# First cross attention: two of 13 chunks of score maxima joined with two others by a difference, a relu and one VectorE instruction

## The chip, the core and the metric

The kernel runs on one core of a Trainium2 chip. The metric is the device time of one launch in microseconds, the median of several runs. The core has a matrix engine (TensorE, PE in the profile), a vector engine (VectorE, DVE), an engine for functions of one element (ScalarE, ACT), a programmable one (GpSimd, POOL) and a queue that issues transfers (SyncE, SP). Each works through its own list of instructions in order, and they wait for one another on semaphores. Matrix products land in PSUM, which is divided into banks; the other data lie in SBUF, most of them in large arenas that are used again by later stages.

## What is computed

Two layers with two residual parts each: a cross attention of 1024 rows to a context of 6404 rows, a mixture of small experts, a block of self attention with another cross attention, and a quantised feed-forward part. The change touches the first cross attention alone:

```python
q = split_heads(query @ Wq.T + bq)           # 16 heads of 8, 1024 rows
k = split_heads(key @ Wk.T + bk)             # 6404 rows of context
v = split_heads(value @ Wv.T + bv)
attn = jnp.einsum('bhsd,bhtd->bhst', q, k) / jnp.sqrt(jnp.float32(Hd))
attn = jax.nn.softmax(attn, axis=-1)
out = jnp.einsum('bhst,bhtd->bhsd', attn, v)  # then @ Wo.T + bo
```

The softmax takes the exponential of each score less the maximum of its row. So for each head and each of the 1024 query rows the maximum over all 6404 scores is wanted before the exponentials of that row can be made.

## The kernel before

The scores of the first cross attention are made twice. Once they are made with query rows on the partitions, only to take the maximum over the keys; then, with the maximum already added to the queries as a further row of the operand (the "shift"), with the keys on the partitions, to be exponentiated and multiplied with the values.

The work is cut into 8 blocks (`NB0`): four heads by 512 query rows. For the second pass a block is 51 steps, one per 128 keys (`kt`). In a step TensorE makes the scores of two pairs of heads (`scores0(n, hp)`, into the two halves of `ps_s`), ScalarE exponentiates each half, 1024 elements a partition (`exp0`, L1307), and TensorE multiplies them with the values into `ps_o` (`pv0`). In the trace these are the matmuls `ps_s<-arena_b,arena_a` and `ps_o<-probs,arena_d` or `ps_o<-arena_b,arena_d`. A half of `ps_s` is filled again when its exponential is done (`p0_exp`).

During a block's 51 steps the maxima of the next block are taken. A block has 4 tiles of 128 query rows, 4 heads, and 13 chunks of 494 keys: 208 chunks. They are grouped into events (`EVENTS0`): in turn one of two chunks, into the two banks of `ps_m`, and one of one chunk, into `ps_t`. For an event TensorE makes the scores (`max_event0`, the matmuls `ps_m<-arena_a,arena_b` and `ps_t<-arena_a,arena_b`), and VectorE reduces them to one number per row and chunk (L954 for two, L956 for one). There are two places (`MBUF0 = 2`): event e is not made before event e - 2 is reduced (`m0_free`). At the end of a tile a small reduction (L944) takes the maximum over its 13 chunks. Behind a block's last tile four matmuls turn these maxima ("shift") and VectorE adds them to the queries (L952); only then may the block's first scores be made.

The order of all this on TensorE is fixed when the program is built. `max_due0` gives each event a due time in steps, spread evenly over the block with a lead of 2.5 steps; at three points in each step (after the first pair's scores, after the second's, after the product with the values) the events that are due by then are put out.

All matmuls go through one helper, so they stand at one line (L420) in the profile. SyncE loads the context again for the second layer (`c_nat`, into the arena that held the context's transpose) once the first layer's projections are done (`item_mm`).

## Times and profile before

| | us |
|---|---|
| median of 3 runs | 3587.29 |
| lowest and highest | 3575.12, 3593.75 |
| the profiled execution's own time | 3575.97 |
| its span, first to last instruction | 3574.2 |
| busy over the span: TensorE, VectorE, ScalarE, GpSimd | 3211.0, 2737.0, 1937.3, 1630.2 |
| in block 388.3 to 516.6 us: TensorE, VectorE, ScalarE | 112.1, 122.6, 99.2 |
| in the last block, 1104 to 1220 us: TensorE, VectorE, ScalarE | 101.3, 57.8, 102.5 |

The shares over the whole span are a mean over stages that differ; the stage of the change is read from its own stretches. A busy time is the time in which at least one instruction ran; the profile models the ends of matmuls, so a long busy time of TensorE is not yet full work. TensorE's granted clock is 1.00 in the blocks concerned, the upper of its two levels (2.4 GHz).

### The profile page before, as it was taken

The page shows a single profiled execution, that of the slowest core. Times are in us where ns is not written, and L with a number is a line of the kernel's source. Part 1 is how long each engine was busy: PE and PEld are TensorE (multiplying, and loading weights), DVE is VectorE, ACT ScalarE, POOL GpSimd, SP SyncE. Part 2 cuts the span into 40 slices and gives each one's busy share as a digit, 9 for nine tenths or more (in the row PEclk, how much of TensorE's full clock was granted, in tenths as well). Part 3 has the DMA queues.
Part 4 walks back from the last instruction along what each step waited for, and adds up shares of the span by engine and source line. Part 5 has one row for each costly group of instructions (what it writes and reads, how often), then busy time and mean ns, then how long its engine had stood idle before and what let it go on. Part 6 is the DMA issues. An engine that isn't in the chain of part 4 may idle for free.

```text
span 3574.2 us, 54265 instructions
## 1 busy us (share of the span) xinstructions
PE 3211.0 (90%) x21028; PEld 1031.0 (29%) x21028; DVE 2737.0 (77%) x3420; ACT 1937.3 (54%) x2235; POOL 1630.2 (46%) x1055
## 2 busy tenths in 40 slices
PE   7978888888888889986899999999999999999993
PEld 3311111111111353333233333333333333333332
DVE  5689999999996547766777877777777777777636
ACT  4567777777778745442444444444444444444441
POOL 4300000000000205782667777777777777777770
PEclk9889999999999989998999999999999999999996
DMA  1010000000000000000000000000000000000000
GB/s 60 1 39 1 1 1 1 1 1 1 1 1 1 23 14 1 0 0 12 1 1 1 1 1 1 1 1 1 1 1 1 1 1 1 1 1 1 1 1 6
DMA packets 8047, 16.72 MB, mean 5 GB/s; under 512 B 994, under 2 KB 4323, under 8 KB 7683
## 3 DMA queue, kind: packets, MB, share of 16 engines
q1 hardware_dynamic: 7810, 13.49, 1.2%
q8 instruction: 158, 2.59, 0.3%
q14 instruction: 79, 0.64, 0.1%
HBM read 12.97 MB, written 0.52 MB: 4 GB/s over the span
## 4 chain that ended last, share of the span: by engine, by line
PE 72%; DVE 19%; issue 4%; ACT 2%; POOL 1%; DMA 0%; SPq 0%; DVEq 0%; POOLq 0%; ACTq 0%
PE ps_o L420 30%; PE ps_s L420 26%; PE ps_m L420 12%; DVE mpart L954 6%; DVE arena_a L1118 5%; PE ps_t L420 4%; DVE mpart L956 3%; DVE mx L1050 1%; ACT probs L1307 1%; ACT arena_b L1307 1%; DVE ps_t L1140 1%; DVE recip L1155 1%; DVE arena_b L1042 0%; POOL arena_d L1563 0%; DMA arena_c<-in_ctx_t 0%
## 5 line engine op out<-in xcount | busy, mean ns | idle before, releaser
L1118 DVE TENSOR_REDUCE arena_a<-ps_m 128x2 f32<-128x988 f32 x798 | 943.2, 1182 | 355.9 <-PE ps_m L420 352.9
L1457 ACT ACTIVATE probs<-ps_s 128x1024 f32<-128x1024 f32 x408 | 404.7, 1022 | 609.5 <-PE ps_s L420 609.5
L954 DVE TENSOR_REDUCE mpart<-ps_m 128x2 f32<-128x988 f32 x551 | 650.2, 1180 | 57.4 <-PE ps_m L420 33.1
L420 PE MATMUL ps_s<-arena_b,arena_c 64*128 64x512 f16 x4896 | 671.0, 377 | 0.0
L1457 ACT ACTIVATE arena_a<-ps_s 128x1024 f32<-128x1024 f32 x408 | 404.7, 1021 | 314.1 <-PE ps_s L420 314.1
L1307 ACT ACTIVATE probs<-ps_s 128x1024 f32<-128x1024 f32 x408 | 401.6, 1022 | 150.8 <-PE ps_s L420 149.5
L1307 ACT ACTIVATE arena_b<-ps_s 128x1024 f32<-128x1024 f32 x408 | 399.9, 1021 | 84.5 <-PE ps_s L420 83.2
L1528 POOL MEMSET shift_rows<- 128x512 f16 x1 | 0.5, 525 | 914.3 <-DVE arena_b L952 914.3
L420 PE MATMUL ps_o<-probs,arena_a 128*64 128x512 f32 x1632 | 409.1, 608 | 0.0
L956 DVE TENSOR_REDUCE mpart<-ps_t 128x1 f32<-128x494 f32 x553 | 368.7, 667 | 51.4 <-PE ps_m L420 17.8
L420 PE MATMUL ps_o<-arena_a 128*64 128x512 f32 x1632 | 401.4, 600 | 0.0
L1594 POOL TENSOR_TENSOR arena_a<-arena_a,probs 128x1024 f32<-128x1024 f32 x128 | 302.0, 2360 | 195.8 <-ACT probs L1457 194.5
L1592 POOL TENSOR_TENSOR arena_a<-arena_a,probs 128x512 f32<-128x512 f32 x264 | 336.4, 1274 | 101.0 <-ACT probs L1457 80.5
L1592 POOL TENSOR_TENSOR arena_a<-arena_a 128x512 f32<-128x512 f32 x264 | 335.1, 1269 | 81.2 <-ACT arena_a L1457 59.9
L420 PE MATMUL ps_o<-probs,arena_d 128*9 128x512 f32 (+3 forms) x2016 | 366.0, 577 | 1.7 <-ACT arena_d L1405 1.5
L420 PE MATMUL ps_m<-arena_c,arena_b 64*128 64x494 f16 x1596 | 303.5, 377 | 45.2 <-DVE arena_a L1118 44.4
L420 PE MATMUL ps_s<-arena_b,arena_a 32*128 32x512 f16 x1632 | 323.2, 388 | 15.7 <-ACT arena_b L1307 6.7
L420 PEld LDWEIGHTS ps_s<-arena_b,arena_c 64*128 64x128 f16 x4896 | 238.8, 94 | 278.3 <-issue 1.3
L420 PE MATMUL ps_m<-arena_a,arena_b 32*128 32x494 f16 x1111 | 221.5, 387 | 108.5 <-DVE mpart L954 107.3
L420 PE MATMUL ps_s<-arena_a,k_one 64*128 64x512 f16 x1632 | 310.3, 377 | 0.8 <-issue 0.8
L1594 POOL TENSOR_TENSOR arena_a<-arena_a 128x1024 f32<-128x1024 f32 x128 | 301.1, 2352 | 19.9 <-ACT arena_a L1457 1.9
L420 PE MATMUL ps_o<-arena_b,arena_d 128*9 128x512 f32 x1632 | 290.2, 606 | 0.5 <-ACT arena_b L1307 0.5
(251 smaller groups left out, 3397.2 us busy)
## 6 DMA issues: line engine op xcount, KB each, us to landing
arena_c<-in_ctx_t SPq DMA_DIRECT2D x4, 816.0 KB, 8.3
arena_e<-in_wq_s SPq DMA_DIRECT2D x1, 1024.0 KB, 4.8
arena_d<-in_qw SPq DMA_DIRECT2D x1, 576.0 KB, 4.9
x<-in_x SPq DMA_DIRECT2D x1, 512.0 KB, 4.2
arena_e<-in_wff SPq DMA_DIRECT2D x1, 512.0 KB, 5.7
arena_d<-in_wo_s SPq DMA_DIRECT2D x1, 512.0 KB, 4.1
arena_d<-in_wq_c SPq DMA_DIRECT2D x1, 512.0 KB, 3.2
arena_d<-in_wo_c SPq DMA_DIRECT2D x1, 512.0 KB, 4.1
```

The costliest lines, as they stand in the source:

```text
L420: return pe.matmul(o, l, r, start=start, stop=stop, skip_group_check=True)
L954: dve.tensor_reduce(mpart0[:, b % 2, i:i + 2], max_pair0, AX.X, ALU.max).then_inc(sem("m0_free"), 1)
L956: dve.tensor_reduce(mpart0[:, b % 2, i:i + 1], bank[:, 0:MW], AX.X, ALU.max).then_inc(sem("m0_free"), 1)
L1050: dve.tensor_reduce(mx[:, at:at + 1], mslot(n)[:, 0:w], AX.X, ALU.max).then_inc(sem("sm_red"), 1)
L1118: dve.tensor_reduce(mpart1[:, h % 2, 2 * p:2 * p + 2], pair1(e)[:, :, 0:MW], AX.X, ALU.max).then_inc(sem("m1_free"), 1)
L1140: dve.tensor_tensor(ps_t[:, :], ps_t[:, :], half, ALU.add).then_inc(sem("c_add_v"), 1)
L1155: dve.reciprocal(recip[:, s], s_raw[:, s]).then_inc(sem("c_recip"), 1)
L1307: act.activation(probs0[2 * (n % 3) + hp], ps_s[:, hp, :], ACT.Exp).then_inc(sem("p0_exp"), 1)
L1457: act.activation(probs1[n % NSLOT1], ps_s[:, n % 2, :], ACT.Exp).then_inc(sem("p1_exp"), 1)
L1528: pool.memset(shift_rows[:, :], 0.0).then_inc(sem("shift_zero"), 1)
L1592: last = pool.tensor_tensor(acc[:, HALF:], acc[:, HALF:], p[:, HALF:], ALU.add)
L1594: last = pool.tensor_tensor(acc, acc, p, ALU.add)
```

## The change

For blocks 1 to 7 the chunks 11 and 12 of each tile (a) are joined with chunks 9 and 10 (b): the maximum of a and b, element by element, is b + max(a - b, 0). Four steps make it.

- GpSimd makes `q0n`, the negated queries of blocks 1 to 7 (seven instructions of 512 elements), before the first block.
- TensorE makes a - b in one accumulation, q with the keys of a and then -q with the keys of b, for two heads at a time, into a half of `ps_s` (`differences0`: four matmuls of 494 columns). Both halves together are a "copy" slot. Eight copy slots are put between the steps of a block (`SEQ0`, 59 slots in place of 51), each with two fills of `ps_s` and no product with the values.
- ScalarE takes the relu of the half into SBUF (`over_part0`, 988 elements a partition), in the ring of the exponentials.
- TensorE makes chunk b as an event of one chunk ("fold"), and VectorE adds the relu's result and takes the maximum in one `tensor_tensor_reduce`, whose maximum a second row reads out. It waits for the relu (`p0_exp`).

A tile has 36 plain chunks and 8 folds now, where it had 52 chunks; the folds take places of the events of one chunk. Due times are counted in slots. The first block's maxima are taken as before. The four buffers of the relu lie in the arena that `c_nat` is loaded into, so that this load now waits for the last event (`m0_free`) and not for the projections.

```diff
+COPIES0 = [(b, t, jp) for b in range(1, NB0) for t in range(4) for jp in range(2)]
+PLAIN0 = NCH - 4
...
+        for t in range(4):
+            plain = [(c, j) for c in range(PLAIN0 if b else NCH) for j in range(4)]
+            folds = [(PLAIN0 + hp, 2 * jp + f) for jp in range(2) for hp in range(2) for f in range(2)] if b else []
+            singles = 0
+            while plain or folds:
+                if len(events) % 2 == 0 and len(plain) >= 2:
+                    events.append(("max", b, t, [plain.pop(0), plain.pop(0)]))
+                elif folds and (singles >= 6 or not plain):
+                    events.append(("fold", b, t, [folds.pop(0)]))
+                    singles += 1
+                else:
+                    events.append(("max", b, t, [plain.pop(0)]))
+                    singles += 1
+                if b and len(events) == ends[-1] + 1:
+                    events.append(("shift", b - 1, 0, []))
         ends.append(len(events))
...
+def sequence0():
+
+    seq = []
+    for b in range(NB0):
+        for kt in range(KT):
+            seq.append(("kt", b * KT + kt))
+            for c in range(8 * b, min(8 * b + 8, len(COPIES0))):
+                _, t, jp = COPIES0[c]
+                if (122 * t + 40 * jp) // 10 + 2 == kt:
+                    seq.append(("copy", c))
+    return seq
...
+        q0n = view(arena_b, 5120, [(NB0 - 1) * HALF], F16)
+        over0 = [view(arena_c, 2 * MW * i, [2, MW]) for i in range(4)]
...
-            load(c_nat, a["ctx"].rearrange("(t p) d -> p t d", p=P), "ctx1_in", [("item_mm", len(ITEMS0))])
+            load(c_nat, a["ctx"].rearrange("(t p) d -> p t d", p=P), "ctx1_in", [("m0_free", len(EVENTS0))])
...
+                    for n, (c, j) in enumerate(chunks):
                         r, g = slice(32 * j, 32 * j + 32), b // 2
-                        q = g * T + b % 2 * HALF + t * P
+                        q = g * T + b % 2 * HALF + tile * P
                         last = mm(bank[n][:, 0:MW], q0[r, q:q + P], k0[r, g * CTXP + MAT[c]:g * CTXP + MAT[c] + MW])
                 last.then_inc(sem("m0_mm"), 1)
...
+            def differences0(n, hp):
+
+                b, t, jp = COPIES0[n]
+                g, c = b // 2, PLAIN0 + hp
+                if t == 0:
+                    pe.wait_ge(sem("q0_neg"), b)
+                q = g * T + b % 2 * HALF + t * P
+                qn = (b - 1) * HALF + t * P
+                for f in range(2):
+                    r = slice(32 * (2 * jp + f), 32 * (2 * jp + f) + 32)
+                    mm(pair_s[hp][:, f, 0:MW], q0[r, q:q + P], k0[r, g * CTXP + MAT[c + 2]:g * CTXP + MAT[c + 2] + MW], True, False)
+                for f in range(2):
+                    r = slice(32 * (2 * jp + f), 32 * (2 * jp + f) + 32)
+                    last = mm(pair_s[hp][:, f, 0:MW], q0n[r, qn:qn + P], k0[r, g * CTXP + MAT[c]:g * CTXP + MAT[c] + MW], False, True)
+                last.then_inc(sem("s0_mm"), 1)
+
+            def fill0(at, hp):
+
+                kind, n = SEQ0[at]
+                if at:
+                    pe.wait_ge(sem("p0_exp"), 2 * at + hp - 1)
+                if kind == "kt":
+                    scores0(n, hp)
+                else:
+                    differences0(n, hp)
...
+            fill0(0, 0)
+            fill0(0, 1)
+            for s, (kind, n) in enumerate(SEQ0):
+                if s + 1 < len(SEQ0):
+                    fill0(s + 1, 0)
+                    max_events_due(s + 0.25)
+                    fill0(s + 1, 1)
+                    max_events_due(s + 0.5)
+                if kind == "copy":
+                    max_events_due(s + 1)
+                    continue
                 pv0(n)
-                max_events_due(n + 1)
+                max_events_due(s + 1)
...
+                    c, j = chunks[0]
+                    at = t * 4 * NCH + 4 * c + j
+                    to = mpart0[:, b % 2, at:at + len(chunks)]
+                    if kind == "fold":
+                        n, hp = COPIES0.index((b, t, j // 2)), c - PLAIN0
+                        dve.wait_ge(sem("p0_exp"), 2 * COPY_AT0[n] + hp + 1)
+                        over = over0[2 * (n % 2) + hp][:, j % 2, :]
+                        dve.tensor_tensor_reduce(over, bank[:, 0:MW], over, 1.0, LOWEST, ALU.add, ALU.max, to)\
+                            .then_inc(sem("m0_free"), 1)
+                    elif len(chunks) == 2:
...
+            def over_part0(n, hp):
+
+                act.wait_ge(sem("s0_mm"), 2 * COPY_AT0[n] + hp + 1)
+                if n >= 2:
+                    act.wait_ge(sem("m0_free"), FOLDED0[n - 2] + 1)
+                act.activation(over0[2 * (n % 2) + hp], pair_s[hp][:, :, 0:MW], ACT.Relu).then_inc(sem("p0_exp"), 1)
...
-            for n in range(KTS0):
+            for kind, n in SEQ0:
+                if kind == "copy":
+                    over_part0(n, 0)
+                    over_part0(n, 1)
+                    continue
...
+            for b in range(1, NB0):
+                q = q0[:, (b // 2) * T + b % 2 * HALF:(b // 2) * T + (b % 2 + 1) * HALF]
+                pool.tensor_scalar(q0n[:, (b - 1) * HALF:b * HALF], q, -1.0, None, ALU.mult).then_inc(sem("q0_neg"), 1)
```

TensorE in the second block's steps, before. `ps_t` and `ps_m` are events, `ps_s` scores, `ps_o` the product with the values:

```order
L420 MATMUL ps_t<-arena_a,arena_b 128x494
L420 MATMUL ps_m<-arena_a,arena_b 128x494 x2
L420 MATMUL ps_s<-arena_b,arena_a 128x512 x4
L420 MATMUL ps_t<-arena_a,arena_b 128x494
L420 MATMUL ps_o<-arena_b,arena_d 9x512 x4
L420 MATMUL ps_m<-arena_a,arena_b 128x494 x2
L420 MATMUL ps_s<-arena_b,arena_a 128x512 x2
L420 MATMUL ps_t<-arena_a,arena_b 128x494
L420 MATMUL ps_s<-arena_b,arena_a 128x512 x2
L420 MATMUL ps_m<-arena_a,arena_b 128x494 x2
L420 MATMUL ps_o<-probs,arena_d 9x512 x4
```

Between the two products with the values stand three events, and two score fills of two matmuls each.

The same engine at about the same place now, with one copy slot's fills (`ps_s<-arena_a,arena_b`, 494 columns, four matmuls each):

```order
L469 MATMUL ps_s<-arena_b,arena_a 128x512 x2
L469 MATMUL ps_o<-probs,arena_d 9x512 x2
L469 MATMUL ps_o<-arena_b,arena_d 9x512 x2
L469 MATMUL ps_t<-arena_a,arena_b 128x494
L469 MATMUL ps_s<-arena_b,arena_a 128x512 x2
L469 MATMUL ps_m<-arena_a,arena_b 128x494 x2
L469 MATMUL ps_s<-arena_b,arena_a 128x512 x2
L469 MATMUL ps_o<-arena_b,arena_d 9x512 x4
L469 MATMUL ps_t<-arena_a,arena_b 128x494
L469 MATMUL ps_s<-arena_a,arena_b 128x494 x4
```

Between products stand two events, one on each side of a score fill; the fills with differences take the place of score fills.

The same engine a few slots on, in block 2's first tile, where the fifth fold of a tile (the `ps_t` row) stands:

```order
L469 MATMUL ps_o<-probs,arena_d 9x512 x2
L469 MATMUL ps_o<-arena_b,arena_d 9x512 x2
L469 MATMUL ps_t<-arena_a,arena_b 128x494
L469 MATMUL ps_s<-arena_a,arena_b 128x494 x4
L469 MATMUL ps_m<-arena_a,arena_b 128x494 x2
L469 MATMUL ps_s<-arena_a,arena_b 128x494 x4
L469 MATMUL ps_o<-arena_b,arena_d 9x512 x4
```

This fold is made one place ahead of the differences (the first row of 494 columns x4) whose relu it is added to.

VectorE at the end of a tile before:

```order
L954 TENSOR_REDUCE mpart<-ps_m 128x2
L956 TENSOR_REDUCE mpart<-ps_t 128x1
L944 TENSOR_REDUCE shift_rows<-mpart 128x4
L954 TENSOR_REDUCE mpart<-ps_m 128x2
L956 TENSOR_REDUCE mpart<-ps_t 128x1
```

And now, at a tile's first folds; the two rows of L1035 are one `tensor_tensor_reduce`:

```order
L1040 TENSOR_REDUCE mpart<-ps_t 128x1
L1038 TENSOR_REDUCE mpart<-ps_m 128x2
L1035 ISA arena_c,mpart<-ps_t,arena_c 128x494
L1035 ISA mpart 128x1
L1038 TENSOR_REDUCE mpart<-ps_m 128x2
```

The fold stands where an event of one chunk stood, and has a second row, the readout.

## Rows read from the trace of the kernel before

**Rows 1.** the page's first line, of the profiled execution

```profile
span 3574.2 us, 54265 instructions
```

**Rows 2.** busy time by stretch: stretch us, its length, each engine's busy us, clock

```profile
388.30:516.60 128.30, 112.08 (x833) 22.97 (x832) 122.60 (x147) 99.18 (x104) 0.00 (x0) 1.00 0.00 1
1104.00:1220.00 116.00, 101.26 (x676) 19.82 (x676) 57.78 (x171) 102.48 (x111) 3.84 (x3) 0.96 0.00 1
1108.00:1170.00 62.00, 54.69 (x365) 10.38 (x362) 30.15 (x24) 55.08 (x60) 0.00 (x0) 0.99 0.00 1
```

**Rows 3.** groups by line: VectorE's reductions of the maxima, its two-input TENSOR_TENSOR

```profile
L954 DVE TENSOR_REDUCE mpart<-ps_m 128x2 f32<-128x988 f32 x551 | 650.2, 1180 | 57.4 <-PE ps_m L420 33.1 <-PE ps_t L420 14.3
L956 DVE TENSOR_REDUCE mpart<-ps_t 128x1 f32<-128x494 f32 x553 | 368.7, 667 | 51.4 <-PE ps_m L420 17.8 <-PE ps_t L420 16.0
L1140 DVE TENSOR_TENSOR ps_t<-ps_t,probs 128x512 f32<-128x512 f32 x256 | 176.7, 690 | 42.8 <-ACT probs L1457 42.5
```

**Rows 4.** the chain of waits from 640 to 650 us: start us, us, what

```profile
641.07 0.33 PE ps_m L420 x2
641.42 1.20 DVE mpart L954
642.67 0.38 PE ps_m L420 x2
643.05 0.98 PE ps_o L420 x8
```

**Rows 5.** instructions in order of time, 700 to 706 us, TensorE only here

```profile
700.35 0.60 PE L420 MATMUL ps_o<-probs,arena_d 128*9 128x512 f32 x2
701.33 0.38 PE L420 MATMUL ps_t<-arena_a,arena_b 32*128 32x494 f16 x1
701.72 0.38 PE L420 MATMUL ps_m<-arena_a,arena_b 32*128 32x494 f16 x2
702.24 1.04 PE L420 MATMUL ps_o<-arena_b,arena_d 128*9 128x512 f32 x8
703.22 0.38 PE L420 MATMUL ps_t<-arena_a,arena_b 32*128 32x494 f16 x1
703.57 0.38 PE L420 MATMUL ps_m<-arena_a,arena_b 32*128 32x494 f16 x2
704.37 0.38 PE L420 MATMUL ps_t<-arena_a,arena_b 32*128 32x494 f16 x1
704.67 1.04 PE L420 MATMUL ps_o<-probs,arena_d 128*9 128x512 f32 x8
```

**Rows 6.** VectorE in order of time, 650 to 659 us

```profile
650.35 1.18 DVE L954 TENSOR_REDUCE mpart<-ps_m 128x2 f32<-128x988 f32 x1
651.45 0.67 DVE L956 TENSOR_REDUCE mpart<-ps_t 128x1 f32<-128x494 f32 x1
652.04 1.18 DVE L954 TENSOR_REDUCE mpart<-ps_m 128x2 f32<-128x988 f32 x1
...
658.52 0.24 DVE L944 TENSOR_REDUCE shift_rows<-mpart 128x4 f16<-128x52 f32 x1
658.67 0.66 DVE L956 TENSOR_REDUCE mpart<-ps_t 128x1 f32<-128x494 f32 x1
```

**Rows 7.** ScalarE in order of time, 1102 to 1120 us

```profile
1105.83 1.94 ACT L1307 ACTIVATE arena_b<-ps_s 128x1024 f32<-128x1024 f32 x2 [2.16 <-PE ps_s L420]
...
1114.26 2.91 ACT L1307 ACTIVATE probs<-ps_s 128x1024 f32<-128x1024 f32 x3
1117.07 2.85 ACT L1307 ACTIVATE arena_b<-ps_s 128x1024 f32<-128x1024 f32 x3
```

**Rows 8.** GpSimd at 190 us; a DMA issue; VectorE's last division

```profile
189.71 1.16 POOL L1524 TENSOR_SCALAR arena_a<-zeros,cols 128x124 f16<-128x124 f16 x2
...
arena_c<-in_ctx SPq DMA_DIRECT2D x1, 0.5 KB, 14.1
...
1163.97 3.36 DVE L969 RECIPROCAL recip<-ps_m 128x512 f32<-128x512 f32 x1 [2.53 <-PE ps_m L420]
```

More of the change, by code:

```diff
@@ L47 @@
 MASKED = -1e30
+LOWEST = -3e38
 ROUND = 1.5 * 2.0 ** 23
@@ L89, with max_due0 @@
 SHIFT_AT0 = {b: e for e, (kind, b, _, _) in enumerate(EVENTS0) if kind == "shift"}
-ITEMS_TO0 = [sum(n for _, _, _, n in EVENTS0[ENDS0[0]:e]) for e in range(len(EVENTS0))]
-LEAD0 = 2.5
-def max_due0(e):
-    s = ITEMS_TO0[e] / (PER0 + 1)
-    return KT * s * (1 - LEAD0 / KT) if s < 1 else KT * s - LEAD0
+FOLDED0 = {}
+TILE_END0 = {}
+for e, (kind, b, t, chunks) in enumerate(EVENTS0):
+    if kind != "shift":
+        TILE_END0[b, t] = e
+    if kind == "fold":
+        FOLDED0[COPIES0.index((b, t, chunks[0][1] // 2))] = e
+def sequence0():
[8 more added lines that the diff above has]
+    return seq
+SEQ0 = sequence0()
+KT_AT0 = {n: s for s, (kind, n) in enumerate(SEQ0) if kind == "kt"}
+COPY_AT0 = {n: s for s, (kind, n) in enumerate(SEQ0) if kind == "copy"}
+SEQ_PER0 = KT + 8
+LEAD0 = 2.5
+def max_due0():
+    due = []
+    for e, (kind, b, _, chunks) in enumerate(EVENTS0):
+        if kind == "shift":
+            due.append(due[-1] if b < NB0 - 1 else SEQ_PER0 * b - LEAD0)
+            continue
+        first = e == 0 or EVENTS0[e - 1][0] != "shift" and EVENTS0[e - 1][1] < b
+        made = 0 if first else made + n
+        n = len(chunks)
+        start, end = SEQ_PER0 * (b - 1) - (LEAD0 if b > 1 else 0), SEQ_PER0 * b - LEAD0
+        due.append(start + (end - start) * made / (4 * 4 * (NCH - 2 * (b > 0)) + 1))
+    return due
 CHUNKS_S = [(t, c0, min(HALF, P * (t + 1) - c0)) for t in range(NT) for c0 in range(0, P * (t + 1), HALF)]
@@ L462, in max_event0 @@
             def max_event0(e):
-                kind, b, at, items = EVENTS0[e]
+                kind, b, tile, chunks = EVENTS0[e]
                 if e >= MBUF0:
@@ L528, in _ @@
             issued = ENDS0[0]
-            due = [max_due0(e) for e in range(len(EVENTS0))]
+            due = max_due0()
             def max_events_due(at):
@@ L938, in final0 @@
             def final0(e):
-                _, b, i, _ = EVENTS0[e]
-                t = i // (4 * NCH)
+                _, b, t, _ = EVENTS0[e]
+                at = t * 4 * NCH
                 dve.wait_ge(sem("m0_free"), e + 1)
-                part = mpart0[:, b % 2, t * 4 * NCH:(t + 1) * 4 * NCH].rearrange("p (c j) -> p j c", j=4)
+                part = mpart0[:, b % 2, at:at + 4 * (NCH - 2 * (b > 0))].rearrange("p (c j) -> p j c", j=4)
                 dve.tensor_reduce(rows4[:, t, :, ROW_SHIFT0], part, AX.X, ALU.max, negate=True).then_inc(sem("m0_final"), 1)
             whole = None
-            for e, (kind, b, i, items) in enumerate(EVENTS0):
+            for e, (kind, b, t, chunks) in enumerate(EVENTS0):
                 dve.wait_ge(sem("m0_mm"), e + 1)
@@ L959, in _ @@
                     whole = None
-                if kind == "max" and (i + items) % (4 * NCH) == 0:
+                if kind != "shift" and TILE_END0[b, t] == e:
                     whole = e
-                if whole is not None and b == NB0 - 1 and i + items == PER0:
+                if whole is not None and b == NB0 - 1 and t == 3:
                     final0(whole)
```

38 lines of the change are left out of this document (10 added, 28 removed).

## The prediction

> **What bounds the kernel now.** I read the stretches first. The change touches only the first cross attention, which is over at 1220 of the 3574.2 us [rows 1]. In the stretch 388.3 to 516.6 us, one of its blocks, VectorE is busy 122.6 of 128.3 us, TensorE 112.1 and ScalarE 99.2 [rows 2]. In the last block, 1104 to 1220 us, there are no maxima left to take and ScalarE leads with 102.5 of 116 us. So while maxima are taken for the next block, something around VectorE sets the pace, 128.3 us per block, and seven blocks run so.
>
> The groups by line say what VectorE does there: reductions of two chunks (1.18 us) and of one (0.667 us) in turn [rows 3]. It also idles 57.4 and 51.4 us ahead of them, waiting for TensorE. VectorE is not simply full.
>
> The chain of waits shows the loop. A chunk's matmul takes 0.33 us, its reduction 1.20, the next matmul into the same PSUM bank starts only then and takes 0.38, and behind it on TensorE's queue stands the product with the values, 0.98 us [rows 4]. With the hand-over gaps that is one turn from 641.07 to 644.03, 2.96 us. The order of time shows why [rows 5]. Between the products at 700.35 and 702.24 stand two chunk matmul groups ("events"), and the interval is 1.89 us. Between 702.24 and 704.67 stand three, and the third (704.37, bank ps_t) has to wait until the first (703.22, the same bank) is reduced: 2.43 us. Where the doubled event is the one that is waited for, it is the 2.96 us of the chain. There are two banks, so a third event between two products always pays a reduction.
>
> The order of instructions tells how often that happens: in two blocks of before, 68 of the 102 intervals hold three events, 30 hold two, 4 hold four. With 2.70 us (the mean of 2.43 and 2.96), 1.89, and 3.51 for four (one more step of 0.81), this gives (183.6 + 56.7 + 14.0) / 2 = 127.2 us a block. Measured are 128.3, so about 1.1 us is left for the turn of a block, where ScalarE is seen to idle 2.16 us [rows 7]. The loop by rows explains the stage.
>
> **The change, part by part.** *Fewer items.* A block has 208 chunk reductions before; afterwards 144 plain chunks and 32 folds, 176. By the order, 59 slots take the place of 51 steps (eight copy slots are added), with 119 events of maxima in them: two per slot, of 3 items together. Intervals with three events fall from 34 a block to 2. In 33 intervals stand two events. Eight intervals hold a fill with differences, also with two events, and each is followed by one with two score fills and four events, which is two slots in one interval. The third event with its wait is what goes; what is late next is the question.
>
> *ScalarE.* Per slot it has two instructions. Back to back they start every 0.93 us (1114.26 to 1117.07 for three) [rows 7], so a slot needs 1.86 us. The two relu instructions of a copy slot read 988 elements instead of 1024; I cost them as exponentials. ScalarE's need per block is 59 x 1.86 = 110 us, against 51 x 1.86 = 95 before.
>
> *TensorE.* With two events the interval is 1.89 us in the trace [rows 5]. There ScalarE's pace and TensorE's own work coincide, so its own work is at most that. In a copy slot the product with the values is missing (0.98 us) and two differences of four matmuls stand in place of two score fills of two. Even at 0.38 us for each extra pair that adds 0.76, less than goes. The copy slots cost TensorE nothing beyond ScalarE's 1.86.
>
> *VectorE.* A doubled reduction starts 1.10 us before the single one behind it (650.35 to 651.45), a single one 0.59 before the next (651.45 to 652.04) [rows 6]. A slot with a plain single needs 1.69 us. The fold is not in this trace; it adds PSUM and SBUF, keeps the maximum, and then reads it out in a second instruction. The two-input TENSOR_TENSOR of 512 elements, also one input from PSUM and fp32, takes 0.690 [rows 3], hardly more than the plain reduction of 494 with 0.667. For the readout I bound from 0 to 0.15 us, the step from the small reduction of the tile's end to the next instruction (658.52 to 658.67) [rows 6], and take 0.15. That gives 0.59 + 0.15 = 0.74 us per fold and 1.84 per slot with a fold, just under ScalarE's 1.86. As the fold's upper bound I take the step of the doubled reduction, 1.10, plus 0.15 = 1.25 (half rate, a rival below).
>
> *The slot.* ScalarE 1.86, VectorE 1.69 to 1.84, TensorE at most 1.89: all three lie together, and TensorE works in order. I take 1.90 us, with 1.87 and 2.00 as its ends. 59 x 1.90 = 112.1 us.
>
> *Three small costs.* Two intervals with three events: 2 x 0.81 = 1.6. One early fold: in blocks 2 to 7 the first fold of a tile's second half stands one place before the differences that it needs, so VectorE waits for a fill (0.38) and a relu (1.02), 1.4 us, with TensorE soon held behind it. The turn of a block stays 1.1. The block comes to 112.1 + 1.6 + 1.4 + 1.1 = 116.2 us.
>
> *What hides the rest.* GpSimd negates seven slices of q, 512 elements each, right after its last padding at 191 us. At 0.6 us per 124 elements, half of the two in 1.16 [rows 8], one costs at most 2.4 us. TensorE asks for the first in the third slot of the first block, after two slots of 1.9 us and the filling of the pipe; one that comes late would delay that block by those 2.4 us, once. The load of the context for the second layer moves from the end of the projections to behind the last maximum, and SP holds the later weights behind it. It needs 14.1 us and its reader on VectorE comes after the last division (1163.97 + 3.36) [rows 8]. The maxima end near 1104 - 7 x 12 = 1020 us and the divisions near 1084, so some 60 us of cover stand against 14.1; without cover the price would be those 14. The last block is unchanged.
>
> *The sum.* 128.3 - 116.2 = 12.1 us a block, seven blocks: 85 us off. The profiled execution took 3575.97 us (span 3574.2), which gives 3491. The median of the runs, 3587.29, lies 11 above it; 85 off the median is 3502. I forecast 3500.
>
> **The rivals.** *A: ScalarE, TensorE and VectorE do not reach 1.90.* Balanced engines with two buffers each lose time to one another. From 1108 to 1170 us, where TensorE also made the row sums, ScalarE ran 60 instructions in 62 us, one in 1.03 [rows 2]; a slot of 2.07 us gives 122.1 + 4.1 = 126.2 us a block, a gain of 2 and a time near 3573. Against it: the longer instructions for row sums (on TensorE) are what broke that stretch, and none is in the blocks changed. I expect at most half of this.
>
> *B: the fold runs at half rate and VectorE stays the bound: slower.* At 1.25 us a fold, a slot with one takes 1.10 + 1.25 = 2.35. 32 x 2.35 + 27 x 1.90 + 4.1 = 130.6 us a block, 2.3 more than before: 16 us lost, 3603 from the median. It decides against the change from 1.18 us per fold on (32 x 2.28 + 51.3 + 4.1 = 128.3). For it speaks that no row has such an instruction. Against it speaks that two fp32 inputs, one of them in PSUM, run at full rate in the 256 TENSOR_TENSOR instructions [rows 3]. The Trainium skill, page "Vector Engine (DVE) Microarchitecture Reference", section "Points that are easy to get wrong", has a rule on this side: a scalar-tensor-tensor with two SBUF sources wider than bf16 runs at half throughput, as no read port is left for the accumulator. One of the fold's two sources lies in PSUM, so I hold the rule not to apply; no run so far shows it.
>
> *C: the copies delay the folds.* If each of the 32 folds waited, say, 0.3 us for its relu, as VectorE has about 0.06 us to spare per slot, 32 x 0.24 = 8 us a block would go and the time would be 3556. Against it: a tile's first differences stand in the order before or beside its first fold, with a product of 0.98 us between, about as long as the relu; only the early fold named above is short of that.
>
> **How the numbers follow.** The forecast (slot 1.87 to 1.97) 0.60, A 0.18 (half of it still more than 18 us faster), B 0.10, C 0.12. Its own range: at 1.87 and a free readout 114.4 us a block, 97 off; at 2.00 the block takes 122.1 and 43 go. From either base that is 3478 to 3544. For 8 in 10 I add most of A and C and leave B and the rest of A out: 3465 to 3572. About 0.5% (18 us) is what a measurement can tell from no change. Faster: 0.60 + 0.09 + 0.10 = 0.79; within it 0.11 (the rest of A and C); slower 0.10.
>
> **What would show it.** After the change the interval between products should be near 1.9 us almost everywhere, ScalarE busy over 95% of a block and VectorE's idle time no longer put down to three events. The fold's two rows should add to about 0.8 us; over 1.2 would make me wrong and B right. A block should take 114 to 119 us and the last maximum should fall near 1020 us. From there to the end nothing should change.

## The result and the profile after

The changed kernel takes 3543.78 us in the median (3542.47 to 3548.19, four runs), the kernel before, in runs beside it, 3582.89 (3575.12 to 3593.75): a ratio of 0.9887, 95% interval 0.9863 to 0.9911. It is faster, by 39 us where 85 had been worked out. The time lies inside the range; the effect is a little under half of its forecast size.

The page's first line and the stretches after: the first changed block that is undisturbed at its edges, then five blocks together, from the second turn (VectorE's add of the shift) to the seventh. Columns as in [rows 2].

```profile
span 3546.4 us, 55275 instructions
```

```profile
354.30:475.40 121.10, 111.12 (x853) 22.88 (x851) 104.42 (x156) 111.33 (x119) 0.00 (x0) 0.97 0.00 1
354.30:959.80 605.50, 556.37 (x4289) 116.28 (x4291) 522.60 (x780) 560.07 (x595) 0.00 (x0) 0.98 0.00 1
```

A block takes 121.1 us, not 128.3 [rows 2] and not 116.2. VectorE fell from 122.6 to 104.4 us of a block; ScalarE rose from 99.2 to 112.0 (560.07 / 5) and now leads, with TensorE at 111.3 (556.37 / 5) close behind. The granted clock of these stretches, 1.00 in [rows 2], reads 0.97 and 0.98.

The turns give the blocks' length best. The rows of the line that adds the shift, in the kernel before and in the changed one: count, duration, start of the first and the last.

```profile
L952 DVE TENSOR_TENSOR arena_b<-ps_t,arena_b x7: 692/692/693, 201.5 to 978.1; 128x512 f16<-128x512 f32 x7
L952 DVE TENSOR_TENSOR arena_b<-ps_m,arena_b x1: 692/692/692, 1104.4 to 1104.4; 128x512 f16<-128x512 f32 x1
```

```profile
L1026 DVE TENSOR_TENSOR arena_b<-ps_m,arena_b x6: 690/692/692, 354.3 to 959.8; 128x512 f16<-128x512 f32 x6
L1026 DVE TENSOR_TENSOR arena_b<-ps_t,arena_b x2: 691/692/692, 230.3 to 1079.7; 128x512 f16<-128x512 f32 x2
```

Seven blocks lie between the first and the last turn: 902.9 us before, 129.0 each, and 849.4 after, 121.3 each. From the last turn to the end nothing changed: 2469.8 us before (3574.2 - 1104.4), 2466.7 after. But the first turn comes at 230.3 us instead of 201.5, in a stretch whose instructions the change did not touch. Of the 53.5 us that the blocks save, these two profiled executions show only 27.8 in the span (3574.2 to 3546.4).

The new VectorE rows beside those of [rows 3]:

```profile
L1038 DVE TENSOR_REDUCE mpart<-ps_m 128x2 f32<-128x988 f32 x468 | 552.8, 1181 | 89.7 <-PE ps_m L469 61.5 <-PE ps_t L469 26.5
L1040 DVE TENSOR_REDUCE mpart<-ps_t 128x1 f32<-128x494 f32 x264 | 176.2, 668 | 61.9 <-PE ps_m L469 30.9 <-PE ps_t L469 25.8
L1035 DVE CUSTOM_DVE_ANT_0 arena_c<-ps_t,arena_c 128x494 f32<-128x494 f32 x224 | 149.7, 668 | 49.5 <-PE ps_t L469 25.2 <-ACT arena_c L1391 10.6 <-PE ps_m L469 9.3
L1035 DVE DVE_READ_ACCUMULATOR2_ANT mpart<- 128x1 f32 x224 | 18.6, 83 | 0.0
L1391 ACT ACTIVATE arena_c<-ps_s 128x988 f32<-128x988 f32 x112 | 105.2, 992 | 11.7 <-PE ps_s L469 11.1
```

A fold is 0.668 us and its readout 0.083, 0.75 together. The forecast 0.74 was a step, from one start to the next, and the step is shorter. VectorE in order of time, 366 to 372 us:

```profile
368.76 0.66 DVE L1035 CUSTOM_DVE_ANT_0 arena_c<-ps_t,arena_c 128x494 f32<-128x494 f32 x1
369.35 0.08 DVE L1035 DVE_READ_ACCUMULATOR2_ANT mpart<- 128x1 f32 x1
369.35 1.18 DVE L1038 TENSOR_REDUCE mpart<-ps_m 128x2 f32<-128x988 f32 x1
```

The readout and the next reduction start at the same time, 0.59 us after the fold (0.60 in the median of this trace's folds that another instruction follows at once). Of the folds' idle time 10.6 us are put down to the relu.

TensorE in order of time, 375 to 383 us; between the first product with the values and the next lies a copy's slot:

```profile
375.65 1.04 PE L469 MATMUL ps_o<-probs,arena_d 128*9 128x512 f32 x8
377.22 0.38 PE L469 MATMUL ps_t<-arena_a,arena_b 32*128 32x494 f16 x1 [0.53 <-ACT arena_c L1391]
...
378.32 0.38 PE L469 MATMUL ps_m<-arena_a,arena_b 32*128 32x494 f16 x2 [0.71 <-DVE mpart L1038]
...
378.90 0.38 PE L469 MATMUL ps_t<-arena_a,arena_b 32*128 32x494 f16 x1
...
380.00 0.38 PE L469 MATMUL ps_m<-arena_a,arena_b 32*128 32x494 f16 x2 [0.71 <-DVE mpart L1038]
...
380.35 0.60 PE L469 MATMUL ps_o<-probs,arena_d 128*9 128x512 f32 x2
...
381.33 0.38 PE L469 MATMUL ps_t<-arena_a,arena_b 32*128 32x494 f16 x1
...
381.69 0.38 PE L469 MATMUL ps_m<-arena_a,arena_b 32*128 32x494 f16 x2
...
382.21 1.05 PE L469 MATMUL ps_o<-arena_b,arena_d 128*9 128x512 f32 x8
```

In an ordinary slot (380.35 to 382.21) two events stand between the products and the interval is 1.86 us: the third event of [rows 5] is gone. In the interval with a copy's slot (375.65 to 380.35) TensorE has two slots' events, 4.70 us, and idles 0.53, 0.71 and 0.71 of them. In this one VectorE waits 1.88 us, until 376.48, for the relu of the block's early fold; the block's other seven intervals of this kind take 3.74 to 3.99 us, where two slots at 1.90 had been forecast.

**Where ScalarE waits.** ScalarE in order of time, 393 to 408 us, and under it the stretches of 2 us around its waits:

```profile
393.51 1.88 ACT L1391 ACTIVATE arena_c<-ps_s 128x988 f32<-128x988 f32 x2
395.46 2.85 ACT L1398 ACTIVATE probs<-ps_s 128x1024 f32<-128x1024 f32 x3
398.19 1.04 ACT L1398 ACTIVATE arena_b<-ps_s 128x1024 f32<-128x1024 f32 x1
400.20 1.94 ACT L1398 ACTIVATE arena_b<-ps_s 128x1024 f32<-128x1024 f32 x2 [0.97 <-PE ps_s L469]
402.68 1.94 ACT L1398 ACTIVATE probs<-ps_s 128x1024 f32<-128x1024 f32 x2 [0.54 <-PE ps_s L469]
404.50 1.89 ACT L1391 ACTIVATE arena_c<-ps_s 128x988 f32<-128x988 f32 x2
406.80 1.02 ACT L1398 ACTIVATE probs<-ps_s 128x1024 f32<-128x1024 f32 x1 [0.41 <-PE ps_s L469]
```

```profile
394.00:396.00 2.00, 1.83 (x17) 0.41 (x15) 1.64 (x2) 1.93 (x3) 0.00 (x0) 1.00 0.00 0
396.00:398.00 2.00, 1.52 (x11) 0.49 (x15) 2.00 (x4) 2.00 (x3) 0.00 (x0) 1.00 0.00 0
398.00:400.00 2.00, 2.00 (x15) 0.38 (x7) 1.09 (x2) 1.23 (x2) 0.00 (x0) 0.57 0.00 0
400.00:402.00 2.00, 2.00 (x11) 0.13 (x8) 1.63 (x3) 1.80 (x2) 0.00 (x0) 0.57 0.00 0
402.00:404.00 2.00, 2.00 (x24) 0.52 (x20) 1.54 (x3) 1.46 (x3) 0.00 (x0) 1.00 0.00 0
```

Behind a copy's relus (393.51) TensorE is busy only 1.52 of 2 us; then its clock falls to the lower level (1.2 GHz) for 3.4 us, and ScalarE waits 0.97 + 0.54 + 0.41 us for scores. Cut into windows of 10 us, the five blocks after hold ten that read below 1.00, before three (338.1 to 978.1 us). Twice the shortfall of the clock, summed over the windows, is the time at the lower level: 26.8 us after, 9.4 before; a second profile of each shows 23.8 and 3.4 (the expectations below put 3 to 6 for before). It is called the half-clock time below, and is always that of five blocks from the second turn to the seventh.

The falls stand at other places, too. In the kernel before each of those in the five blocks begins within 1 us of a block's turn, as here, with the turn at 593.9:

```profile
592.00:594.00 2.00, 1.44 (x16) 0.47 (x10) 1.25 (x3) 0.05 (x1) 0.00 (x0) 0.84 0.00 0
594.00:596.00 2.00, 2.00 (x14) 0.13 (x8) 1.68 (x2) 1.56 (x2) 0.00 (x0) 0.50 0.03 8
```

In the changed kernel seven begin in the five blocks, each 3 to 5 us after the start of a copy's second relu; two more profiles of it show seven each, again all behind a copy.

### The profile page after: what moved, and what is told of

Same layout as the page of the kernel before. It is cut to its first block, busy times and chain, and to the rows that moved or that the text cites. A ratio compares the mean times of both kernels' runs of the same rounds, so it can differ in the third digit from the quotient of the medians.

```text
span 3546.4 us, 55275 instructions
## 1 busy us (share of the span) xinstructions
PE 3240.5 (91%) x21252; PEld 1049.8 (30%) x21252; DVE 2615.8 (74%) x3503; ACT 2028.5 (57%) x2347; POOL 1641.1 (46%) x1062
## 4 chain that ended last, share of the span: by engine, by line
PE 74%; DVE 14%; issue 6%; ACT 5%; POOL 1%; DMA 0%; SPq 0%; DVEq 0%; ACTq 0%; POOLq 0%
PE ps_o L469 30%; PE ps_s L469 29%; PE ps_m L469 11%; DVE arena_a L1202 5%; PE ps_t L469 3%; DVE mpart L1038 2%; ACT probs L1398 2%; ACT arena_b L1398 2%; DVE mpart L1040 1%; DVE mx L1134 1%; DVE ps_t L1224 1%; DVE recip L1239 1%; DVE arena_b L1126 0%; ACT arena_c L1391 0%; POOL arena_d L1662 0%
## 5 line engine op out<-in xcount | busy, mean ns | idle before, releaser
L1038 DVE TENSOR_REDUCE mpart<-ps_m 128x2 f32<-128x988 f32 x468 | 552.8, 1181 | 89.7 <-PE ps_m L469 61.5
L469 PE MATMUL ps_m<-arena_a,arena_b 32*128 32x494 f16 x952 | 212.3, 401 | 37.0 <-DVE mpart L1038 31.9
L1040 DVE TENSOR_REDUCE mpart<-ps_t 128x1 f32<-128x494 f32 x264 | 176.2, 668 | 61.9 <-PE ps_m L469 30.9
```

Of the source, the lines that this page charges most:

```text
L469: return pe.matmul(o, l, r, start=start, stop=stop, skip_group_check=True)
L1038: dve.tensor_reduce(to, max_pair0, AX.X, ALU.max).then_inc(sem("m0_free"), 1)
L1040: dve.tensor_reduce(to, bank[:, 0:MW], AX.X, ALU.max).then_inc(sem("m0_free"), 1)
```

## The experiments

Each is an edit of the changed kernel. The length of a block is the mean of the seven between the first turn and the last; "the five middle blocks" leave out the first of these, which is longer in most profiles (124.0 us in the changed kernel's first), and the last. In the five middle blocks the changed kernel's three profiles show 121.1, 121.0 and 121.4 us a block, in all seven 121.3, 121.6 and 121.4.

**The two kernels again**, beside each other.

> The kernel before, once more, to see the mean granted clock of several executions beside those of the changed kernel (0.954 to 0.957 in its four). Theory A, the clock in the first block's stretch takes one of two courses by small differences of timing, whatever the kernel: the executions of before scatter, some near 0.969 (3575 us), some near 0.955 (3590 to 3600 us). Theory B, the change itself brings the lower clock: all executions of before lie at 0.965 or above.

> The changed kernel once more. Theory A (chance of timing): at least one execution has a mean clock near 0.968, and takes about 28 us less, 3515 us. Theory B (the change brings it): all lie at 0.954 to 0.957 and 3541 to 3549 us.

Before took 3591.01 us again (ratio 0.9994, 0.9967 to 1.0021), the changed kernel 3536.06 (0.9865, 0.9814 to 0.9916). In the profiles the first turn came at 223.4 and 212.5 us, the blocks took 128.1 and 121.6. So the gain of a block repeats, and the first stretch varies by itself, in both kernels. The mean clock of before scattered between 0.959 and 0.969, much as theory A had it, and that of the changed kernel between 0.951 and 0.962, which neither theory had. TensorE's row from 50 to 170 us, of before, of before again, and of the changed kernel in two of its profiles:

```profile
50.00:170.00 120.00, 114.42 (x396) 47.73 (x394) 78.75 (x95) 61.20 (x124) 41.50 (x36) 0.86 0.00 1
```

```profile
50.00:170.00 120.00, 117.93 (x327) 50.63 (x328) 64.21 (x75) 49.31 (x96) 34.57 (x30) 0.63 0.00 1
```

```profile
50.00:170.00 120.00, 120.00 (x296) 50.69 (x296) 58.70 (x69) 44.40 (x89) 31.16 (x27) 0.51 0.00 0
```

```profile
50.00:170.00 120.00, 115.02 (x398) 48.00 (x396) 78.33 (x94) 59.75 (x120) 42.41 (x37) 0.85 0.00 1
```

At a clock of 0.86, 0.63, 0.51 and 0.85 the first turn stood at 201.5, 223.4, 230.3 and 199.6 us. That is a spread of 30 us ahead of the change, and the profiled execution from which the prediction read its rows (3575.97) was one of the shortest. In the rows with the lower clock the engines get through fewer instructions (296 of TensorE's in place of 396).

**The first stretch: spread its work evenly, or start it later.** Two tries at that clock.

```diff
-  while made < len(ITEMS0) and (made - 5) * ENDS0[0] * 9 < (e + 1) * (len(ITEMS0) - 5) * 10:
+  while made < len(ITEMS0) and (made - 5) * ENDS0[0] < (e + 1) * (len(ITEMS0) - 5):
```

> The changed kernel with the projections spread over all 140 events of the first block rather than over the first nine tenths (one factor in the pacing), so that TensorE is less dense before 200 us. If the 28.8 us ahead of the first turn (230.3 against 201.5 us) come from TensorE falling to half clock while it has no pause, the clock of 50 to 170 us rises from 0.50 to 0.8 or more and the time falls by 10 to 28 us to 3516 to 3534. If density does not decide it, the clock stays at 0.50 there and the time at 3541 to 3549 or some us above.

```diff
+  load(arena_b[:, 6912:8192], a["ctx_t"][:, 0:1280], "ctx_in")
-  pe.wait_ge(sem("ctx_in"), 16 * 4)
+  pe.wait_ge(sem("ctx_in"), 16 * 5)
```

> The changed kernel with one more load of 655 KB that TensorE waits for, which moves its start from 19.7 to about 21.6 us, where before had it. Theory A, the course of the clock hangs on such a difference: the clock of 50 to 170 us is 0.8 or more as in before, and the time falls to about 3517. Theory B: it stays at 0.50 and the time is 3543 to 3550.

The first took 3539.03 us (first turn at 212.8, clock 0.70 from 50 to 170 us), the second 3537.12 (224.6, clock 0.67). Both lie among the values that the unchanged order shows. Neither mends the clock; why it falls there in one execution and not in the next stays open.

**The turn and the early fold.** One puts the shift behind the second event of the new block instead of the first; the other puts one copy of a block one slot earlier, so that its fold comes behind it.

```diff
-  if b and len(events) == ends[-1] + 1:
+  if b and len(events) == ends[-1] + 2:
```

> The changed kernel with the turn of the maxima put behind two events of the next block rather than behind one, so that TensorE does not stand at the turn until the last reduction and the tile's end are through. Theory A, part of the missing 5 us a block is this stand (ScalarE idles 3.02 and 1.57 us about the turn): blocks take 118.0 to 120.0 us instead of 121.1 to 121.6. Theory B, the turn costs nothing that is not lost elsewhere: 121 to 122 us.

```diff
-  if (122 * t + 40 * jp) // 10 + 2 == kt:
+  if (122 * t + 40 * jp) // 10 + 2 - (t == 0 and jp == 1) == kt:
```

> The changed kernel with the second copy slot of a block's first tile one step earlier, so that no fold stands ahead of its differences. If the early fold costs what the prediction put on it, 1.4 us a block, blocks 2 to 7 take 119.7 us (119.3 to 120.3) instead of 121.1; if VectorE's spare time takes it up, they stay at 121 or above.

Each took a block to 120.2 us (one run each, 3515.93 and 3526.04 us in all). With the earlier copy the waits of VectorE in the five blocks, first of the changed kernel, then of the experiment (us in total, times, longest), show the cost gone:

```profile
DVE arena_c L1035 <- ACT arena_c L1391: 8.7, 5, 1.9
```

```profile
DVE arena_c L1035 <- ACT arena_c L1391: 0.3, 1, 0.3
```

Its five middle blocks took 119.6 us ((938.8 - 340.7) / 5) against 121.1: 1.5 us a block less, where the early fold had been forecast at 1.4. The half-clock time was 20.4 us in both experiments, so some of either gain is the clock's. Blocks with one fall (3.4 us of half-clock time) can be compared alone: 119.3 to 119.5 us in both experiments, 120.1 to 120.5 in the changed kernel, about 1 us less.

The later turn takes the early fold away as well: it shifts the events by a place, and in the order of its program no fold stands ahead of its differences. The waits ahead of the folds in its five blocks hold none for a relu:

```profile
DVE arena_c L1035 <- PE ps_t L469: 9.7, 29, 0.5
DVE arena_c L1035 <- PE ps_m L469: 8.3, 9, 1.5
```

So this experiment does not price the turn.

**Which engine sets the pace.** Two kernels take work from one engine. In the first the exponentials take 640 of 1024 columns from the fourth step on, in the second the plain reductions of blocks 1 to 7 read 256 of 494 columns; the rest is left out.

```diff
-  act.activation(probs0[2 * (n % 3) + hp], ps_s[:, hp, :], ACT.Exp).then_inc(sem("p0_exp"), 1)
+  act.activation(probs0[2 * (n % 3) + hp][:, 0:640] if n >= 3 else probs0[2 * (n % 3) + hp],
+                 ps_s[:, hp, 0:640] if n >= 3 else ps_s[:, hp, :], ACT.Exp).then_inc(sem("p0_exp"), 1)
```

> The changed kernel with exponentials of 640 of the 1024 columns of each half (the rest of the weights is left from before): ScalarE's work per block falls from 112 us to about 80. Theory A, ScalarE sets the pace now: blocks fall to between 108 and 115 us, where VectorE (104.5 busy) and TensorE (111 busy) stop them. Theory B, the hand-over between TensorE and VectorE sets it as before: blocks stay at 118 to 121 us.

```diff
-  dve.tensor_reduce(to, max_pair0, AX.X, ALU.max).then_inc(sem("m0_free"), 1)
+  dve.tensor_reduce(to, max_pair0[:, :, 0:256] if b else max_pair0, AX.X, ALU.max).then_inc(sem("m0_free"), 1)
-  dve.tensor_reduce(to, bank[:, 0:MW], AX.X, ALU.max).then_inc(sem("m0_free"), 1)
+  dve.tensor_reduce(to, bank[:, 0:256 if b else MW], AX.X, ALU.max).then_inc(sem("m0_free"), 1)
```

> The changed kernel with plain reductions in blocks 1 to 7 over 256 of the 494 columns (the other scores do not count for the maximum), folds whole: VectorE's work per block falls by some 36 us. Theory A, ScalarE sets the pace: blocks stay within 3 us of 121, at 118 to 121. Theory B, VectorE with TensorE sets it: they fall to 113 us or below.

Less work for ScalarE took a block to 114.4 us (3456.21 us in all), less for VectorE only to 119.8 (3534.88), one run each. The five blocks, the one with shorter exponentials and the one with shorter reductions:

```profile
320.60:889.90 569.30, 519.08 (x4289) 109.76 (x4292) 517.20 (x780) 411.83 (x595) 0.00 (x0) 0.99 0.00 1
```

```profile
349.80:946.90 597.10, 543.74 (x4289) 105.76 (x4285) 353.84 (x781) 558.97 (x596) 0.00 (x0) 0.99 0.00 1
```

VectorE lost a third of its busy time (522.6 to 353.8) and the blocks hardly moved: they lie in theory A's 118 to 121 us. ScalarE sets the pace now; TensorE's part in it is tried below.

**What the copies give back.** The two chunks are left out altogether, with no copies, folds or negated queries; 51 slots a block.

```diff
-  plain = [(c, j) for c in range(PLAIN0 if b else NCH) for j in range(4)]
+  plain = [(c, j) for c in range(NCH - 2 if b else NCH) for j in range(4)]
-  folds = [(PLAIN0 + hp, 2 * jp + f) for jp in range(2) for hp in range(2) for f in range(2)] if b else []
+  folds = [...] if False else []
-  for c in range(8 * b, min(8 * b + 8, len(COPIES0))):
+  for c in ():
-SEQ_PER0 = KT + 8
+SEQ_PER0 = KT
...
```

> Chunks 11 and 12 of blocks 1 to 7 are simply left out of the maxima: 11 plain chunks, no copy slots, no differences, no relu, no folds and no negated queries, 51 slots again. ScalarE's work falls by 16 instructions a block to about 97 us, the reductions stay as many as in the changed kernel. By the count of events (119 in 51 intervals, 34 with two at 1.89 us and 17 with three at 2.70) plus 3 us for the turn a block takes 113 us. Theory A (ScalarE sets the pace of the changed kernel): 111 to 116 us, so that the copies cost 6 to 10 us a block of what the missing chunks save. Theory B (the hand-over of VectorE and TensorE sets it): 119 to 122 us, as with the copies.

A block took 113.1 us (one run, 3465.67 us in all), where the count of events had given 113. Fewer items are worth 128.5 (the mean of the two profiles of before) - 113.1 = 15.4 us a block; the copies and folds give 8.3 of them back. The half-clock time is 6.8 us here, two falls, both at a turn: without copies the clock hardly falls.

**Both small edits together**, beside the changed kernel.

> The later turn and the earlier copy slot together. They gained 1.1 to 1.4 and 1.1 to 1.4 us a block alone; if they add, blocks take 118.5 to 119.2 us and the median falls by 15 to 20 us against the changed kernel of the same rounds. If ScalarE's own 112 us and the rest take it up, 120 us and under 10 us.

> The changed kernel beside it, in the same rounds: 3529 to 3556 us, median near 3540, and 0.985 to 0.988 of before.

Together they took 3536.03 us (0.9841, 0.9799 to 0.9883), the changed kernel 3545.88 (0.9892, 0.9859 to 0.9926). A block took 120.2 us, no less than with either alone. The half-clock time was 24.0 us, longer than with either, but that is not what keeps the gains from adding up. Blocks with one fall take 119.4 us here, as with either edit alone: both edits remove the same wait, that of the early fold. The one middle block without a fall took 118.1 us here; the earlier copy without the later turn shows 118.3 in the last experiment, so by these blocks the later turn itself is worth 0.2 us. The changed kernel's block was 121.4 us again, its half-clock time 30.8.

**Half the products with the values**: each slot multiplies 256 of the 512 columns, the two halves in turn; the other half is left out.

```diff
-  last = mm(ps_o[32 * j:32 * j + 9, :], v0[:, kt, 9 * h:9 * h + 9],
-            probs0[2 * (n % 3) + j // 2][:, (j % 2) * HALF:(j % 2 + 1) * HALF], False, kt == KT - 1)
+  lo = HALF // 2 * (kt % 2)
+  last = mm(ps_o[32 * j:32 * j + 9, lo:lo + HALF // 2], v0[:, kt, 9 * h:9 * h + 9],
+            probs0[2 * (n % 3) + j // 2][:, (j % 2) * HALF + lo:(j % 2) * HALF + lo + HALF // 2], False, kt >= KT - 2)
```

> The changed kernel with the product with the values over 256 of the 512 query columns, the lower half in even key steps and the upper in odd ones (half of the products are left out): TensorE's work per step falls by about 0.45 us, ScalarE's and VectorE's stay whole. In the changed kernel TensorE spends 22 to 27 us of five blocks at half clock, before 3 to 6. Theory A (ScalarE sets the pace, and TensorE's density brings falls of the clock that ScalarE then waits out): under 8 us of five blocks at half clock, and blocks at 115 to 118 us, ScalarE's 112 plus the turn, the early fold and small waits. Theory B (the clock's falls are not of TensorE's making and cost nothing): 15 us or more at half clock, blocks at 119 to 122 us.

Less work for TensorE made a block longer, 123.3 us (one run, 3553.01 in all), which no theory had expected. The five blocks show why:

```profile
339.30:952.50 613.20, 554.51 (x4290) 126.78 (x4293) 523.92 (x781) 554.07 (x595) 0.00 (x0) 0.78 0.00 1
```

The granted clock fell from 0.98 to 0.78. So less work for TensorE lowered its clock here, and the copies' slots, which have no product with the values, became the suspects.

**Give the copies' slots work.** TensorE adds four products with zeros in each of them; the second kernel has the earlier copy of the fold's experiment as well.

```diff
   if kind == "copy":
+      for _ in range(4):
+          mm(ps_o[:, :], zeros16[:, :], q0[:, 0:HALF], False, False)
       max_events_due(s + 1)
```

> Changed: in each of the 56 slots of the copies TensorE makes four products of 512 columns with a matrix of zeros, added to the running output (which they leave as it is), where the other slots have their product with the values; nothing else is changed. Theory (the falls of the granted clock follow from the copies' slots having less work for TensorE): the time at half clock in the five middle blocks falls from the 22 to 27 us seen in the changed kernel to under 10 us, as in the kernel before (3 to 6); each fall of 3.4 us had cost ScalarE 1.9 to 2.6 us of waiting, so a block takes 118.5 to 119.5 us instead of 121.4, and the time is 12 to 20 us below the changed kernel's of the same rounds. Rival (the falls come from elsewhere, or the added 0.98 us of TensorE's work in a slot delays what the ScalarE waits for as much as the falls did): the time at half clock stays at 20 us or more, or a block stays at 121 to 122 us; the time is that of the changed kernel within 6 us. Third (TensorE, busy 111 of 121 us a block, is then the engine that sets the pace): no falls, but a block of 121 to 124 us.

> Changed: as e11_fill, and the copies of the first row tile's second pair stand one slot earlier, which by itself had taken a block from 121.1 to 119.6 us in its five middle ones. Theory (falls from the copies' slots, and the early fold a cost of its own): the two gains add, a block takes 117 to 118 us, 6 to 8 us of it not ScalarE's, and the time is 20 to 30 us below the changed kernel's. Rival (the fold's wait and the falls were one cost, or TensorE's added work undoes the gain): a block of 119.5 us or more, and the time at most 12 us below the changed kernel's.

The first took 3533.6 us (0.9845, 0.9812 to 0.9878), the second 3522.82 (0.9824, 0.9792 to 0.9855). The second has the lowest median of the versions that compute everything and ran several times, 62 us below before (3584.74). Their five blocks, and the first and the last turn of the second:

```profile
356.20:954.60 598.40, 570.99 (x4449) 126.94 (x4451) 525.45 (x781) 561.99 (x595) 0.00 (x0) 1.00 0.01 1
```

```profile
340.70:933.70 593.00, 572.15 (x4449) 127.25 (x4445) 526.02 (x781) 560.80 (x595) 0.00 (x0) 1.00 0.01 1
L1028 DVE TENSOR_TENSOR arena_b<-ps_t,arena_b x2: 691/692/692, 219.3 to 1051.3; 128x512 f16<-128x512 f32 x2
```

The clock reads 1.00. The half-clock time is 0 in the first and 3.4 us in the second (one fall, at a turn), against 26.8. The five middle blocks take 119.7 us ((954.6 - 356.2) / 5) and 118.6 ((933.7 - 340.7) / 5), 1.5 and 2.6 below the changed kernel's 121.2, with more work on TensorE; all seven take 119.8 and 118.9 against 121.4.

The changed kernel's own blocks say the same. With one fall (3.4 us of half-clock time) its middle blocks take 120.1 to 120.5 us, with two (6.4 to 6.8 us) 121.5 to 121.8, with three (10.1 us) 122.7; with the zeros and no fall they take 119.7. So the cause of the falls is shown: it is the missing work of these slots. A fall costs a block about 1 us, less than the 1.9 us that ScalarE waits behind one.

The size came out short: the first's block lies just above the 119.5 expected, the second's 0.6 above its 118. Their times are 10 and 20 us below the median of the changed kernel's 14 runs (3543.2), where 12 to 20 and 20 to 30 were expected. The changed kernel was not run in the same rounds, and the first's six runs (3514.25 to 3553.72) overlap with those 14 (3521.14 to 3567.69): its gain is seen in the blocks, not clearly in the time. All six runs of the second lie below the changed kernel's median.

Without falls the blocks repeat closely: three in a row of the second kernel take 118.3 us. Two turns on ScalarE in the second kernel, and its evacuations of the output in the five blocks:

```profile
698.57 1.94 ACT L1400 ACTIVATE arena_b<-ps_s 128x1024 f32<-128x1024 f32 x2 [1.57 <-PE ps_s L469]
...
816.87 1.94 ACT L1400 ACTIVATE arena_b<-ps_s 128x1024 f32<-128x1024 f32 x2 [1.57 <-PE ps_s L469]
```

```profile
L1405 ACT ACTIVATE arena_e<-ps_o 128x512 f32<-128x512 f32 x5 | 3.1, 628 | 0.0
```

A clean block, without falls and early fold, is 118.3 us (816.87 - 698.57): ScalarE's 112.2 (560.80 / 5) and 6.1 of waiting, 1.57 of them at the turn. Against the 119.7 of the first kernel, whose clock does not fall either, the early fold is worth 1.4 us. In the clean blocks an interval between products takes 1.94 us with two events and score fills, and 2.12 with two events and the differences.

## Why the prediction was half right

**What bounds the kernel** was read rightly. The prices of the intervals, with 17 third events left and 3 us for the turn, gave 113 us for a block without the two chunks, and 113.1 were measured; in the changed kernel nearly all of the third events are gone, and less work for VectorE hardly shortens a block. Which engine is late next was right as well, ScalarE.

**The fold** is cheaper than forecast, and that its rows add to 0.75 us is luck. The forecast's 0.74 us was a step, of which 0.15 were for the readout; the readout holds nothing up, and the step is 0.60, that of a plain single (0.59). A slot with a fold needs 1.70 us of VectorE, not 1.84. Rival B is dead: the fold's 0.668 us is the full rate, the plain reduction of as many elements taking 0.667 [rows 3]. The Trainium skill's rule of half throughput, page "Vector Engine (DVE) Microarchitecture Reference", section "Points that are easy to get wrong", speaks of two SBUF sources. The trace agrees that it does not reach a fold with one source in PSUM (0.668 us); two wide SBUF sources were in no run here.

**The early fold** was right: 1.4 us without falls of the clock, about 1 with one. So were what hides the load (from the last turn to the end 2466.7 us against 2469.8) and the negation: the seven instructions take 10.25 us (1.46 each, where at most 2.4 had been put), end at 229.68 us, just ahead of the first turn at 230.3, and no wait of TensorE for them shows.

**The slot** is the step that failed. 59 slots at 1.90 us were to take 112.1 us, waits of the balanced engines included. ScalarE alone needs 112.0 to 112.2. The 59 x 1.86 = 109.7 left out its evacuation of the output (0.63 us once a block). It also took 0.93 for the step of three dense instructions, where their rows give 0.937 (2.81 / 3) and the mean over the block is 0.945 ((112.2 - 0.63) / 118). That is 2.5 us a block too little. The waits came on top: a clean block without the early fold is 118.3 us where the working gives 116.2 - 1.4 = 114.8. Of these 3.5 us 2.5 are ScalarE's and 1.0 waiting; at the turn ScalarE waits 1.57 us where the working put 1.1. That two buffers do not hide every wait was rival A, and it holds a small share of truth: 6.1 us of waiting a block, not 5.1, far from A's ten more.

The working also let the copies' slots cost TensorE nothing, 0.76 us added against 0.98 gone. By the order the two do not fall into the same interval. The differences stand in one that still has its product, and it takes 2.12 us where others take 1.94; the product is missing from the next.

**No term stood for the clock.** This is the second step that failed: a term put at nothing. The clock had read 1.00 in the blocks [rows 2], and a slot with less work for TensorE was taken to be free. That less work had a price: 1.5 us a block in the five middle blocks by the experiment with zeros. The Trainium skill comes near this, page "TensorE: Matmul & The Clock Gate", section "A second HAM failure mode: psum-queue depth-cycling": short idle times between groups of matmuls that go round through PSUM banks make the clock swing between its two levels. The trace agrees (a fall behind a stretch with 1.52 of 2 us busy, with the idle times of TensorE shortly ahead of the falls no longer than 0.71 us each); in the prediction it would have been a reason to doubt the copies' slots.

So a middle block is 118.3 + 1.4 + 1.5 = 121.2 us, the mean of the three profiles (121.1, 121.0, 121.4). The 1.4 and 1.5 are differences of the same kernels, so this sum could not fail to close; what bears them out are the blocks compared by their falls: about 1 us for the early fold, and about 1 for each fall with some 1.5 falls a block. Against the predicted 116.2 us that is 3.5 too little for slots and waits and 1.5 for the clock.

**The base of the sum** took some more. From the first turn to the end the profiles show 3372.7 and 3365.0 us before, 3316.1, 3320.6 and 3319.7 after: 50 us saved in the mean, so 35 of the 85 were lost in the blocks. The medians show 39. The rest lies ahead of the first turn, where the profiles of the changed kernel stood at 199.6 to 230.3 us and those of before at 201.5 and 223.4. Whether the first stretch is slower in the changed kernel by more than chance, with three profiles and two, is open. The part behind the last turn varies less: 2466.7 to 2469.8 us in most profiles, 2478.9 and 2478.4 in those of the halved products and of the first kernel with zeros.

**Rival C** (folds late by 0.3 us each) did not come: 8.7 us of waiting for relus in five blocks, all of it five early folds.

## What to carry to other kernels

When a change takes work from a matrix engine in a steady loop, ask what the clock will make of the gap: a slot with less to do cost more here than one filled with products of zeros. Look for the work that a change adds and the work that it takes away interval by interval; they need not meet in the same one. Compare steps with steps: the duration of a row is not what it costs the next instruction. Price the engine that will be late next by its busy time per round, every instruction counted, not by its densest stretch. And look at how much of the time before the change varies from run to run, before a sum is hung on one profiled execution.

## What was unexpected of the hardware

Half the products with the values brought TensorE's granted clock from 0.98 to 0.78 and the block from 121.4 to 123.3 us; 32 products with zeros a block brought it to 1.00 and the block to 119.8 (all seven blocks; 119.7 in the five middle ones). In the first stretch it was 0.51 with TensorE busy 120.0 of 120 us, and 0.86 with 114.4 of 120: a full busy row is no sign of the upper clock. The readout behind a fold shows 0.083 us and delays nothing: in nearly all cases the next instruction starts with it.
